# The first two tiles of a four-layer stack go through each layer in turn, with a row buffer for tile 1 and a new order of the engines' queues

## The edit

Tile 1 gets rows of its own (`second_rows`) and its own block of layer 0's weights (`w0b`), and its transposed rows are put in the buffers of x3 (layer 1) and x1 (layer 2). TensorE now does layer 0 of tiles 0 and 1, layer 1 of both, layer 2 of both, then layer 3 of tile 0, and enters the loop with layer 1 of tile 2. A3 and B3 are loaded ahead of the first adapter, bounded ahead of it, and their bound is carried over the partitions at the end of tile 0's layer 1. The bounds of W3's parts stand on ScalarE ahead of those of tile 1's x2 and around them. B3's raw values have a place of their own over W3, and the first pass through the old loop body on ScalarE and VectorE is written out with a new order. The core of the diff:

```diff
         expo = sb("expo", [P, 3], F32)
         flip = sb("flip", [P, 3], F32)
...
         def xT_of(n, u):
 
+            if is_second(u) and n < 2:
...
             return xT[0] if n == 2 and is_last(u) else xT[n]
 
         def on_tensor(n, u):
 
 
-            return isinstance(u, int) and (u == 0 or n == 0 and u == 1 or n > 0 and is_last(u))
...
+            column = 3 + n if is_second(u) else 3 if n == 2 and is_last(u) else n
             return unscale[:, column:column + 1]
 
...
+                    b = sp.value_load(batch[0:1, 2 + h:3 + h], min_val=0, max_val=B - 1)
+                    sp.dma_start(second_rows[rows, :], x[bass.ds(b, 1)].rearrange("b c d -> (b c) d")
+                                 ).then_inc(second_loaded, 16)
+                    a = sp.value_load(w0id[0:1, 2 + h:3 + h], min_val=0, max_val=NA - 1)
+                    sp.dma_start(w0b[rows, rows], W0[bass.ds(a, 1)].rearrange("a c d -> (a c) d")
+                                 ).then_inc(w0b_loaded, 16)
+
             def load_w3():
                 for c in range(NCHUNK):
                     cols = slice(c * WCHUNK, c * WCHUNK + WCHUNK)
...
             tile_loads(0)
             load_w1(2)
             load_w1(3)
+            load_second()
             load_b1(1)
             load_b1(2)
+            sp.dma_start(a3raw, A3.rearrange("p k n -> p (k n)")).then_inc(a_loaded[1], 16)
+            sp.dma_start(b3raw, B3).then_inc(b3_loaded, 16)
             sp.wait_ge(ctl_ready, 1)
             load_first_adapter()
-            tile_loads(1)
-            sp.dma_start(a3raw, A3.rearrange("p k n -> p (k n)")).then_inc(a_loaded[1], 16)
-            sp.dma_start(b3raw, B3).then_inc(b3_loaded, 16)
             load_w3()
             tile_loads(2)
-            transpose_parts(1, 1)
             transpose_parts(0, 2)
+            transpose_parts(2, 1)
             store(0)
-            with sp.Fori(2, NT - 1) as t:
+            tile_loads(3)
+            transpose_parts(1, 2)
+            transpose_parts(0, 3)
...
             high_part(0, 0)
             high_w1([0])
             copy_high_transposed(0, 0)
-            high_w1([1, 2, 3])
+            high_w1([1])
+            row_bound(0, 1)
+            high_w1([2])
+            high_part(0, 1)
+            high_w1([3])
             high_b(b1raw, b1[:, :], 3 * R1, (b1_loaded, 32), B1_)
-            for c in range(NCHUNK):
-                bound_chunk(c, raw, WN, raw_chunks(0)[c], over_w3(4 + c), c)
+            bound_chunk(0, a3raw, K * N3, (a_loaded[1], 16), over_w3(4), FROM_A3, UNITS - 1)
+            bound_b(P, b3raw, (b3_loaded, 16), over_w3(7), FROM_B3)
+            copy_high_transposed(0, 1)
+            act.wait_ge(partmax_ready, AT_E * UNITS)
+            bound_e([0])
             copy_lowT(0)
+            bound_e([1, 2, 3])
+            row_bound(1, 0)
             high_part(1, 0)
             high_first_adapter([0])
             copy_high_transposed(1, 0)
-            high_first_adapter([1, 2])
-            high_part(0, 1)
-            high_first_adapter([3])
+            high_first_adapter([1, 2, 3])
             act.drain().then_inc(tile_whi, 2)
-            bound_chunk(0, a3raw, K * N3, (a_loaded[1], 16), over_w3(4), FROM_A3, UNITS - 1)
-            bound_b(P, b3raw, (b3_loaded, 16), over_w3(7), FROM_B3)
+            copy_lowT(1)
             act.wait_ge(wscale_ready, AT_A3)
             act.wait_ge(partmax_ready, AT_W3 * UNITS)
-            for c in range(NCHUNK):
-                bound_chunk(c, w1raw, WN, (w1_loaded[c], 32), over_w3(4 + c), FROM_W1 + c)
-            copy_high_transposed(0, 1)
+            bound_w3([0, 1])
+            row_bound(1, 1)
+            bound_w3([2])
+            high_part(1, 1)
+            bound_w3([3])
+            copy_high_transposed(1, 1)
+            row_bound(2, 0)
             high_small(AT_A3, a3raw, a3, K * N3, A3_)
             high_b(b3raw, b3[:, HI, :], P, (b3_loaded, 16), B3_)
+            high_part(2, 0)
 
             act.wait_ge(fixed_lo, 2)
+            act.wait_ge(b3_ready, 1)
             high_w3([0])
-            high_part(2, 0)
-            high_w3([1])
             copy_transposed(2, 0)
-            high_w3([2])
-            copy_lowT(1)
-            high_w3([3])
-
-            act.wait_ge(fixed_lo, SMALL_CHUNKS + NCHUNK)
+            high_w3([1, 2, 3])
...
             split_scale(0, 0)
             weight_scale_by_tensor(AT_W1, W1_, FROM_W1, least[0])
             split_low(0, 0)
+            dve.wait_ge(wprep_chain, AT_W1 * WLINKS + WLINKS)
+            row_unscale(0, 0)
             copy_low_transposed(0, 0)
-            fixed_low(AT_W1, w1raw, WN, w1, W1_, whi_ready, 0, wlo_ready)
-            row_unscale(0, 0)
+            low_w1([0])
+            add_x1(1)
+            low_w1([1])
+            row_scale(0, 1)
+            low_w1([2])
+            split_low(0, 1)
+            low_w1([3])
+            low_rank_max(AT_A3, FROM_A3)
+            copy_low_transposed(0, 1)
             link(nc.vector.tensor_scalar(c1[:, :], wscale[:, W1_:W1_ + 1], winv[:, A1_:A1_ + 1], winv[:, B1_:B1_ + 1],
                                          ALU.mult, ALU.mult))
             make_low(0)
             prepare_b1()
+            low_rank_row(AT_A3)
             add_x2(0)
-            split_scale(1, 0)
-            weight_scale_by_tensor(AT_E, SLOT, 0)
+            low_rank_scale(AT_A3, A3_)
+            low_rank_limit(A3_, least[1], 14)
+            weight_max(AT_E, 0)
+            row_scale(1, 0)
+            row_max(AT_E)
+            weight_scale_of(AT_E, psU[:, CAST_AT:CAST_AT + 1], SLOT)
             split_low(1, 0)
-            add_x1(1)
+            make_low(1)
+            split_adapter(AT_E, 0, 0, [0])
+            row_unscale(1, 0)
             copy_low_transposed(1, 0)
-            split_adapter(AT_E, 0, 0, [0, 1])
-            split_scale(0, 1)
-            split_adapter(AT_E, 0, 0, [2])
-            split_low(0, 1)
+            split_adapter(AT_E, 0, 0, [1, 2])
+            add_x2(1)
             split_adapter(AT_E, 0, 0, [3])
             dve.drain().then_inc(tile_wlo, 2)
-            row_unscale(1, 0)
-            low_rank_scales(AT_A3, A3_, FROM_A3)
-            low_rank_limit(A3_, least[1], 14)
+            row_scale(1, 1)
+            split_low(1, 1)
+            row_unscale(1, 1)
+            copy_low_transposed(1, 1)
+            add_x3(0, True)
             weight_scale_by_tensor(AT_W3, W3_, FROM_W1, least[1])
-            copy_low_transposed(0, 1)
+            row_scale(2, 0)
             fixed_low(AT_A3, a3raw, K * N3, a3, A3_, fixed_hi, 1, fixed_lo)
             prepare_b3()
-            add_x3(0, True)
-            split_scale(2, 0)
-            low_w3([0])
             split_low(2, 0)
-
             dve.wait_ge(wprep_chain, AT_W3 * WLINKS + WLINKS)
             row_unscale(2, 0)
+            low_w3([0])
+            add_x3(1, True)
             low_w3([1])
-            make_low(1)
-            low_w3([2, 3])
-
             link(nc.vector.tensor_scalar(c3[:, :], wscale[:, W3_:W3_ + 1], winv[:, A3_:A3_ + 1], 2.0,
                                          ALU.mult, ALU.mult))
             link(nc.vector.tensor_scalar(c3[:, :], c3[:, :], winv[:, B3_:B3_ + 1], None, ALU.mult))
-            tile_step(1)
-            with dve.Fori(2, NT - 1) as t:
+            low_w3([2])
+            choose_experts(0)
+            add_x1(2)
+            low_w3([3])
+            row_scale(0, 2)
+            weigh_experts(0)
+            split_low(0, 2)
+            gate_rows(0)
+            n, prior, slot = new_adapter(dve, 2, 0)
+            make_out(0)
+            next_scale(1, n, prior, slot)
+            row_scale(2, 1)
+            split_low(2, 1)
+            make_low(2)
+            with dve.If(n > 0):
+                adapter_low(prior, slot, range(1, NCHUNK))
...
+            def layer1_first():
+                pe.wait_ge(xT_ready[0], 16)
+                label_projection(0)
+                for c in range(NCHUNK):
+                    if c == 3:
+                        transposes(0, 1)
+                    pe.wait_ge(whi_ready, c + 1)
+                    pe.wait_ge(wlo_ready, c + 1)
+                    for n in range(HALVES):
+                        product(xT[0], w1, n, blocks_of(c))
+                low_transpose(0)
+                pe.wait_ge(b1_ready, 1)
+                for n in range(HALVES):
+                    low_rank1(0, n)
+                row_over(AT_A3, 2)
+
+            def layer1_second():
+
+                pe.wait_ge(low_ready, 1)
+                pe.wait_ge(xT_ready[0], 32)
+                label_projection(1)
+                cast_over(AT_A3, 2)
+
+                pe.wait_ge(x_ready[1], 1)
+                product(xT_of(0, 1), w1, 0, FIRST)
+                row_over(AT_E)
+                product(xT_of(0, 1), w1, 0, range(4, 6))
+                cast_over(AT_E)
+                product(xT_of(0, 1), w1, 0, range(6, K))
+                product(xT_of(0, 1), w1, 1, FIRST)
+                transposes(1, 0)
```

(187 more changed lines are left out.)

41 lines of the change are left out of this document (15 added, 26 removed).

## The program it belongs to

```python
def reference(x, itok_B_0_15, itok_B_0_2, itok_B_0_7, ...):
    # x is 64 x 64 x 1024 f32; one index of each kind for each of the 64 batch entries
    x = x + einsum('bct,bcd->bdt', x, W0[itok_B_0_15])                    # layer 0, W0 16x64x64
    x = x + (einsum('bsi,oi->bso', x, W1)                                 # layer 1, W1 1024x1024
             + 0.5 * einsum('bsr,or->bso', einsum('bsi,bir->bsr', x, A1[itok_B_0_2]), B1))   # rank 32
    x = x + einsum('bsi,boi->bso', x, W2[itok_B_0_15])                    # layer 2, W2 16x1024x1024
    logits = einsum('btd,ed->bte', x, Wr); logits[:, :, itok_B_0_7[b]] += 5.0
    gates = softmax over the two largest logits, 0 for the other six experts
    h = einsum('btd,erd->bter', x, A3)                                    # 8 experts of rank 16
    return x + einsum('btd,od->bto', x, W3) + 2.0 * einsum('bter,bte,eor->bto', h, gates, B3)
```

## Where the time went without the edit

| | before |
|---|---|
| time, median of 3 runs | 1279.93 us (1279.79 to 1281.74) |
| the profiled execution's own time | 1279.74 us |
| its span in the profile | 1278.0 us |
| mean granted TensorE clock | 0.989 |
| TensorE busy | 1217.6 us, 95% |
| VectorE busy | 686.8 us, 54% |
| ScalarE busy | 538.2 us, 42% |
| GpSimd busy | 44.8 us, 4% |
| moved by DMA | 159.86 MB, mean 125 GB/s |

### One profiled run, no edit

The page is one execution under the profiler, slowest core; times in us unless marked ns, Lnnn a source line. Parts: engine busy times, 40 slices in busy tenths (PEclk is TensorE's granted clock), DMA queues, the critical chain, the costliest instruction groups (busy, mean ns, idle before and its releaser), DMA issues.

```text
span 1278.0 us, 22922 instructions
## 1 busy us (share of the span) xinstructions
PE 1217.6 (95%) x6727; PEld 589.0 (46%) x6728; DVE 686.8 (54%) x1673; ACT 538.2 (42%) x614; POOL 44.8 (4%) x71
## 2 busy tenths in 40 slices
PE   3779999999999999999998999999999999999998
PEld 1334444444444544444444444444444444444443
DVE  5864476344646435664764546435546446355462
ACT  5763455125344116534555344126253225162441
POOL 0100000000000000000000000000000000000000
PEclk9879999999999999999999999999999999999999
DMA  7603564437354346635555353346363264463611
GB/s 276 242 1 52 182 194 88 83 67 214 65 183 83 67 96 189 204 66 188 174 124 182 70 186 75 77 112 175 67 202 65 63 189 93 83 198 83 185 30 34
DMA packets 214151, 159.86 MB, mean 125 GB/s; under 512 B 195984, under 2 KB 196112, under 8 KB 204912
## 3 DMA queue, kind: packets, MB, share of 16 engines
q1 hardware_dynamic: 205488, 96.64, 34.2%
q10 hardware_dynamic: 8640, 62.92, 12.8%
HBM read 95.57 MB, written 16.78 MB: 88 GB/s over the span
## 4 chain that ended last, share of the span: by engine, by line
PE 81%; DMA 3%; ACTq 3%; ACT 3%; DVE 2%; issue 2%; DVEq 0%; SPq 0%
PE psY L1273 43%; PE psZ L1409 22%; PE psY L1288 4%; PE psZ L1220 3%; PE psZ L1415 3%; DMA x2T<-parts 3%; PE psS L1256 3%; PE psS L1264 2%; ACTq L565 1%; ACT parts L506 1%; ACTq L540 1%; ACT w L469 1%; DVE w L802 1%; DVE parts L874 1%; ACT x2T L513 0%
## 5 line engine op out<-in xcount | busy, mean ns | idle before, releaser
L1273 PE MATMUL psY<-w,x1T 128*128 128x512 f16 x1584 | 354.0, 382 | 0.6 <-DVE w L802 0.6
L1273 PE MATMUL psY<-w,x3T 128*128 128x512 f16 x1488 | 329.9, 379 | 3.4 <-DVE xs L889 3.4
L1409 PE MATMUL psZ<-w,x2T 128*128 128x512 f16 x1296 | 289.0, 379 | 4.2 <-DMA x2T<-parts 4.0
L1273 PEld LDWEIGHTS psY<-w,x1T 128*128 128x128 f16 x1584 | 152.7, 99 | 178.3 <-issue 6.1
L1273 PEld LDWEIGHTS psY<-w,x3T 128*128 128x128 f16 x1488 | 143.0, 98 | 184.3 <-DVE xs L889 14.6
L1409 PEld LDWEIGHTS psZ<-w,x2T 128*128 128x128 f16 x1296 | 124.2, 98 | 153.0 <-issue 7.0
L874 DVE SCALAR_TENSOR_TENSOR parts<-xs,scale,parts 128x1024 f16<-128x1024 f32 x96 | 123.3, 1284 | 103.6 <-ACT parts L506 103.6
L802 DVE SCALAR_TENSOR_TENSOR w<-raw,wscale,w 128x2048 f32 (+1 forms) x64 | 148.0, 2352 | 41.0 <-ACT w L462 41.0
L462 ACT ACTIVATE w<-raw,wscale 128x2048 f32 (+1 forms) x64 | 124.7, 1994 | 63.7 <-DVE wscale L715 52.9
L506 ACT ACTIVATE parts<-xs,scale 128x1024 f16<-128x1024 f32 x96 | 110.2, 1148 | 67.0 <-DVE scale L841 57.0
L513 ACT ACTIVATE x3T<-xs 128x1024 bf16<-128x1024 f32 x30 | 31.7, 1057 | 236.6 <-DVE xs L902 236.6
(11 more groups left out here) (187 smaller groups left out, 782.1 us busy)
## 6 DMA issues: line engine op xcount, KB each, us to landing
raw<-in_W ACTq DMA_DIRECT2D x60, 1024.0 KB, 7.5
xs<-in_x SPq DMA_DIRECT2D x64, 256.0 KB, 3.5
out<-xs SPq DMA_DIRECT2D x62, 256.0 KB, 3.0
w<-in_W SPq DMA_DIRECT2D x8, 1024.0 KB, 9.4
raw<-in_W SPq DMA_DIRECT2D x4, 1024.0 KB, 11.7
w<-in_W SPq DMA_DIRECT2D x64, 16.0 KB, 2.1
w<-in_A SPq DMA_DIRECT2D x1, 640.0 KB, 4.0
w<-in_A SPq DMA_DIRECT2D x1, 544.0 KB, 12.4
```

The lines of the kernel that those rows point to most:

```text
L1273: nc.tensor.matmul(psY[:, n * BANK:n * BANK + BANK], xt[:, xp, k, :], w[:, wp, k * D + n * BANK:k * D + n * BANK + BANK], start=(k == 0 an ...
L1409: last = nc.tensor.matmul(psZ[:, cols], xT[1][:, xp, k, :], weights2(v, wp, k, n), start=start, stop=stop)
```

## On the chip

The edit hardly moved the run time (+0.21%).

| | before | after |
|---|---|---|
| time, median of 18 runs each | 1279.86 us (1277.3 to 1282.39) | 1282.43 us (1281.13 to 1284.68) |
| ratio to before, 95% interval | | 1.0021 (1.0013 to 1.0029) |
| span of the profiled execution | 1278.0 us | 1280.0 us |
| mean granted TensorE clock | 0.989 | 0.993 |
| TensorE busy | 1217.6 us | 1214.3 us |

The kernel is 0.2% slower. Its start is 9.45 us faster (129.14 to 119.69), and one pass of the loop later it is 1.3 us behind.

A forecast was written before the change was run, and what follows sets the result against it. The prediction took TensorE's waits for weights to bound the first 130 us: some 19 us idle plus 4 us low clock, up to 23 us, less about 15 us of new waits, net 8 us. Forecast 1272 us, between 1266 and 1278.

The forecast's parts named there:

- the start was bound by waits for weights: In the first 130 us TensorE waits for weights to be bounded and split; 15.4 us idle from 50 to 100 us.
- new waits give back much of it: Before layer 1 of tile 2, new waits return about 15 us of up to 23 us, leaving a net 8 us.
- copy of tile 1's low rank rows: ScalarE splits three adapter parts before copying these rows, so TensorE waits 4 to 5 us there.
- x3 of tile 0: Before the second layer 2, these rows and tile 1's transposed rows come late by about 3 us.
- W3's last two parts: W3's last parts, with row work between them, come late by some 4 us.
- the end of tile 0's layer 1 comes about 2.5 us later: Three row operations of tile 1 stand between VectorE's parts of W1's split, delaying this end by about 2.5 us.
- some 19 us of idle time: TensorE's idle time between 47 and 107 us, counted in the up to 23 us that could go.
- the four terms: New waits before layer 1 of tile 2: about 2.5, 4 to 5, about 3 and some 4 us, given as about 15.
- the low clock costs 4 us over all low-clock products: At the start, low-clock products add an estimated 4 us; tile 0's layer 2 took 13.03 us against tile 1's 10.52.
- whatever the start saves should arrive at the end nearly whole: Later tiles run almost without gaps, so the start's net 8 us should remain nearly whole at the kernel's end.
- The feared way to a slower kernel: Tile 1's low rank copy and W3's split each slip another 6 us, ending at 1284 us; slower by over 0.2%: 0.08.

## Review

### Why the prediction was wrong

The forecast was 1272 us, 8 us below before; the kernel took 1282.43 us, 2.6 above it. The main cause of the measured outcome: the change wins 9.45 us in the first 130 us and loses 10.8 us in the next pass of the loop, because the loads of tile 3 (512 KB of rows, 32 KB of layer 0's weights) now stand in SyncE's queue behind the transpose of tile 1's x3, which waits for VectorE until 124.73 us, and the store of tile 0. They leave at 131.1 to 135.3 us, TensorE wants them at 134.46 us, and the adapter's 4 MB leave at 132.85 us beside them. TensorE waits 7.43 us and loses 2.6 us more to the half clock after it. With the loads put ahead of that transpose and store, and nothing else changed, the kernel took 1274.39 us instead of 1282.43, 0.9959 of before.

Point by point:

- That the start was bound by waits for weights, and that interleaving tile 1 hides them: right. Layer 1 of tile 2 was forecast near 121 us and began at 119.69.
- That new waits give back much of it: right, and the largest were the ones named. The copy of tile 1's low rank rows held TensorE for 4.57 us (forecast 4 to 5), x3 of tile 0 for 2.13 (with the copy of the transposed rows forecast at 3), W3's last two parts for 0.65 and 3.14 (forecast 4).
- That the end of tile 0's layer 1 comes about 2.5 us later: its low rank products began at 50.19 us instead of 48.51, 1.7 later.
- That some 19 us of idle time can be hidden and about 15 come back (the four terms that it names, 2.5, 4 to 5, 3 and 4, sum to 14): right. Between the end of the products of tile 0's layer 1 and layer 1 of tile 2 the labelled idle times sum to 18.9 us before and 14.1 after, which is 4.8 of the 9.45 us won.
- That the low clock costs 4 us over all low-clock products, which would go: the size came out, by another path than the one named. Tile 0's layer 2, the row given for it, again took 12.91 us for 48 products (13.03 before), as it again followed a long wait, the one of 4.57 us. Layer 1 of tile 1 did get the full clock: its products by 12 take 2.75 us each, where 24 took 6.49 and 6.08 us. The 16 transposes of a tile on TensorE, which the forecast did not price, took 1.06 us instead of 1.86 to 1.89, three times. What the idle time leaves of the 9.45 us, 4.7 us by this subtraction, is an estimate of all such work together.
- That "whatever the start saves should arrive at the end nearly whole": this is the step that failed. It was read from the dense loop of before, where no product of layer 0 waits for its loads. There those loads had 13 us between their issue and their use (129.25 to 142.09 us for the weights). The change took 7.6 us off that at TensorE's end and 4.4 at SyncE's, which left 0.8 us. So the saving did not arrive whole: the pass behind the start lost 10.8 us, 7.43 of wait for the loads, 2.6 of low clock after it, the rest small waits. The diff showed the queue's new order, transpose of tile 1's x3, store, then the loads of tile 3; the forecast priced the orders of TensorE, VectorE and ScalarE and not that of SyncE.
- The feared way to a slower kernel, ScalarE's and VectorE's new orders waiting on each other until the kernel ends at 1284 us, did not come. That its 1284 us lies near the measured 1282.43 is chance: the waits it was priced from stayed as forecast.

The late place alone makes only about 2.3 of the 7.43 us of wait; the rest is the adapter's traffic beside the loads. With the adapter's load held back until the small weights had landed, these took 2.2 us instead of 6.8, TensorE waited 2.29 us instead of 7.43, and the kernel took 1278.84 us (the same edit held up ScalarE's row work and cost 2.97 us before layer 2). With only the small weights issued early, the wait was 3.28 us and the kernel took 1276.17 us.

Two remainders stay open. Behind layer 1 of tile 3 all kernels with the change take 0.5 to 2.2 us more to the end of the span than the one before (the 2.2 in the slowest execution of its kernel); no run isolates that. In the traces of before and after, TensorE waits 4.6 us instead of 3.5 there for the transposes of x2 by DMA and 2.2 instead of 1.2 for VectorE's additions to the rows. And the kernel with the loads early is 7.8 us ahead of before at tile 3 and 7.1 at the end in the two traces, but 5.3 us in the medians; its profiled execution (1273.09 us, mean granted clock 0.995) was faster than its median, and the slowest of its six (1276.41 us) had 0.990. Why the clock differs between executions of one kernel is not shown.

### What to carry to other kernels

When one engine is made to reach a point earlier, list every queue that feeds that point, the DMA-issuing one among them, and compare issue time plus landing time with the new time of need, not with the old. A small transfer that is needed soon goes out before a large prefetch: here 32 KB sent out beside 4 MB kept TensorE waiting over 4 us longer than the 512 KB of rows sent before them. A load should stand in its queue where its buffer comes free, not behind a transpose that itself waits for computation: here the buffers were free at 117 us, where the loads went out once they stood first, and behind the transpose and the store they went out at 131.1.

### What the runs showed of the hardware

- The two loads of 16 KB took 6.8 us (median) to land beside the adapter's load and 2.2 us with that load held back. With it, the core's DMA engines moved 385 to 433 GB/s from 136 to 144 us. The Trainium skill, "DMA: Bandwidth & Descriptors", section "Queues, rings and completion order", says that each DMA engine serves its queue rows in turn, a packet at a time. The runs agree so far that a transfer on SyncE's queue is slowed by one on ScalarE's; how the engines shared their time was not measured.
- The same wait of 3.14 us for W3's last part came before the same 12 products in all four kernels with the change. In two traces (after, and loads early) they took 2.75 us, in the other two 5.28 us, and the granted clock between 110 and 120 us was 1.00 in the first two and 0.69 and 0.71 in the others. A wait of this length cost 2.5 us or nothing, and no instruction that runs before that point differs between the four programs. Why the clock fell in two of the four is not shown.
- A wait that the profile calls "issue" can be one for a DMA: the 7.43 us fell to 3.28 and were named when only the small loads were moved. A name can be the wrong DMA as well: with the adapter held back the wait of 2.29 us was put down to the rows, which had landed 0.9 us before it ended.
